# A three-layer attention graph network: layer end and next projection as one pipeline over seven parts of the nodes

### What does this kernel compute?

```python
def _gat_layer(x, src, dst, W, b, a, Wr):
    xl = (x @ W + b).reshape(-1, H, F)          # H = 2, F = 64
    s = jax.nn.leaky_relu(xl[dst] + xl[src], SLOPE)
    logits = jnp.einsum('ehf,hf->eh', s, a)
    m = jax.ops.segment_max(logits, dst, num_segments=N)
    ex = jnp.exp(logits - m[dst])
    denom = jax.ops.segment_sum(ex, dst, num_segments=N)
    alpha = ex / denom[dst]
    out = jax.ops.segment_sum(xl[src] * alpha[:, :, None], dst, num_segments=N)
    out = out + (x @ Wr)[:, None, :]
    out = jax.nn.elu(out)
    return out.mean(axis=1)
...
h = x
for l in range(3):
    h = _gat_layer(h, src, dst, W[l], b[l], attn[l], Wr[l])
```

### What was edited?

The layer end and the projection of the next layer are interleaved over seven parts of the nodes (8, 8, 8, 8, 8, 5 and 4 pairs). The steps of the layer end become one instruction for each part on VectorE, with an exponent for each part on ScalarE, and VectorE also moves the projected rows out of PSUM and adds the bias there (`evict`), in place of three bias matmuls and a ScalarE copy. A pair's product is two matmuls over 64 partitions each, in place of one over a block-diagonal tile of 128. Transposes read `h` directly; the scaling by 1/2 and the subtraction of 1 move into the ScalarE copy after them. Four buffers hold rows for the table in place of two. `acc` is cleared in parts by ScalarE, for the first layer by VectorE ahead of the projection. Weights and bias of the next layer are loaded at the start of the pass, and the bias is spread over 128 partitions by the transfer. Projection code is unrolled, and the last layer stands outside the loop.

```diff
-        hs = sb("hs", [P, 2, 2 * D])
         hT = sb("hT", [P, 2, P])
-        wcat = sb("wcat", [P, 2, HF + D])
-        brow = sb("brow", [1, HF])
-        bias_rest = sb("bias_rest", [1, HF])
-        bias_parts = sb("bias_parts", [1, 3, HF], BF16)
-        xl32 = sb("xl32", [P, 2, 2, HF])
+        wcat = sb("wcat", [P, HF + D])
+        bias_all = sb("bias_all", [P, HF])
+        zero = sb("zero", [P, 1])
+        xl32 = sb("xl32", [P, 4, 2, HF])
...
-        ps_y = [banks[2 + i][:, 0:2 * (HF + D)].rearrange("p (a f) -> p a f", a=2) for i in range(2)]
-        weights_loaded, a_ready, bias_split = sem("weights_loaded"), sem("a_ready"), sem("bias_split")
+        ps_y = [[banks[2 + 2 * i + a][:, 0:HF + D] for a in range(2)] for i in range(2)]
...
+        ENDS = [8, 16, 24, 32, 40, 45, 49]
+        PARTS = len(ENDS)
+        assert ENDS[-1] == PAIRS
...
+        av = acc[:, 0:WINDOWS * HEADS * (D + 1)].rearrange("p (w h f) -> p w h f", w=WINDOWS, h=HEADS)
+        num = av[:, :, :, 0:D]
+        low = ring[:, :, :, :].rearrange("p a s f -> p (a s f)")[:, 0:WINDOWS * HF].rearrange("p (w h f) -> p w h f", w=WINDOWS, h=HEADS)
+        hv = h[:, :].rearrange("p (w f) -> p w f", f=D)
...
+            def load_weights(l):
                 for a in range(2):
                     half = slice(a * D, a * D + D)
-                    sp.dma_start(wcat[half, a, 0:HF], W[bass.ds(l, 1)].rearrange("l d f -> (l d) f")).then_inc(weights_loaded, 16)
-                    sp.dma_start(wcat[half, a, HF:HF + D], Wr[bass.ds(l, 1)].rearrange("l d f -> (l d) f")).then_inc(weights_loaded, 16)
-                sp.dma_start(brow[0:1, :], bias[bass.ds(l, 1), :]).then_inc(weights_loaded, 16)
+                    sp.dma_start(wcat[half, 0:HF], W[bass.ds(l, 1)].rearrange("l d f -> (l d) f")).then_inc(weights_loaded, 16)
+                    sp.dma_start(wcat[half, HF:HF + D], Wr[bass.ds(l, 1)].rearrange("l d f -> (l d) f")).then_inc(weights_loaded, 16)
+                sp.dma_start(bias_all[:, :], bias[bass.ds(l, 1), :].to_broadcast([P, HF])).then_inc(weights_loaded, 16)
                 with nc.allow_non_contiguous_dma(reason="128 numbers, one for each lane"):
                     sp.dma_start(acol[:, 0:1], attn[bass.ds(l, 1)].rearrange("l h f -> (h f) l")).then_inc(weights_loaded, 16)
 
-                def store(j, b):
+            def store_table(l):
+                for j in range(PAIRS):
                     sp.wait_ge(xl_ready, l * PAIRS + j + 1)
-                    sp.dma_start(table[bass.ds(j * 2 * P, 2 * P), :].rearrange("(a p) f -> p a f", a=2),
-                                 xl32[:, b, :, :]).then_inc(stored[b], 16)
-                store(0, 0)
-                with sp.Fori(0, PAIRS // 2) as n:
-                    store(n * 2 + 1, 1)
-                    store(n * 2 + 2, 0)
-                sp.wait_ge(stored[0], (l + 1) * (16 * (PAIRS // 2 + 1)))
-                sp.sem_inc(k["begun"], 1)
-                sp.wait_ge(stored[1], (l + 1) * (16 * (PAIRS // 2)))
-                sp.sem_inc(k["begun"], 1)
+                    sp.sem_inc(k["begun"], 1)
+                    sp.dma_start(table[j * 2 * P:j * 2 * P + 2 * P, :].rearrange("(a p) f -> p a f", a=2),
+                                 xl32[:, j % 4, :, :]).then_inc(stored[j % 4], 16)
...
+            def layer(l, more):
+                for b in range(4):
+                    sp.wait_ge(stored[b], (l + 1) * stores_in(b))
+                    sp.sem_inc(k["begun"], 1)
+                if more:
+                    sp.wait_ge(a_ready, l * 2 + 2)
+                    sp.sem_inc(k["begun"], 1)
+                    sp.wait_ge(y_ready, (l + 1) * (2 * PAIRS))
+                    sp.sem_inc(k["begun"], 1)
+                    load_weights(l + 1)
...
+            load_weights(0)
+            store_table(0)
+            with sp.Fori(0, LAYERS - 1) as l:
+                layer(l, True)
+                store_table(l + 1)
+            layer(LAYERS - 1, False)
...
-            with pe.Fori(0, LAYERS) as l:
-                def turn(j, b):
-                    pe.wait_ge(hs_ready, l * PAIRS + j + 1)
-                    nc.tensor.transpose(ps_hT[b], hs[:, b, :], k["ident"][:, :]).then_inc(hT_ps, 1)
-                def project(j, b, first):
+            def project(l, fresh):
+                def turn(j):
+                    if not fresh and (j == 0 or part_of(j) != part_of(j - 1)):
+                        pe.wait_ge(node_done, (l - 1) * PARTS + part_of(j) + 1)
+                    if j >= 2:
+                        pe.wait_ge(hT_ready, l * PAIRS + j - 1)
+                    pe.sem_inc(k["begun"], 1)
+                    nc.tensor.transpose(ps_hT[j % 2], pair(j), k["ident"][:, :]).then_inc(hT_ps, 1)
+                pe.wait_ge(weights_loaded, l * 96 + 96)
+                turn(0)
+                turn(1)
+                for j in range(PAIRS):
                     pe.wait_ge(hT_ready, l * PAIRS + j + 1)
-                    if not first:
+                    if j >= 2:
                         pe.wait_ge(y_kept, l * PAIRS + j - 1)
-                    for part in range(3):
-                        nc.tensor.matmul(ps_y[b][:, :, 0:HF], k["ones_bf"][0:1, :],
-                                         bias_parts[0:1, part:part + 1, :].to_broadcast([1, 2, HF]), start=(part == 0), stop=False, **ONE)
-                    nc.tensor.matmul(ps_y[b][:, :, :], hT[:, b, :], wcat[:, :, :], start=False, stop=True, **ONE).then_inc(y_ready, 1)
-                pe.wait_ge(weights_loaded, l * 96 + 96)
-                pe.wait_ge(bias_split, l * 4 + 4)
-                turn(0, 0)
-                turn(1, 1)
-                for j in range(2):
-                    project(j, j, True)
-                    turn(j + 2, j)
-                with pe.Fori(1, PAIRS // 2 - 1) as n:
-                    for b in range(2):
-                        project(n * 2 + b, b, False)
-                        turn(n * 2 + (b + 2), b)
-                project(PAIRS - 3, 0, False)
-                turn(PAIRS - 1, 0)
-                project(PAIRS - 2, 1, False)
-                project(PAIRS - 1, 0, False)
+                    for a in range(2):
+                        half = slice(a * D, a * D + D)
+                        nc.tensor.matmul(ps_y[j % 2][a], hT[half, j % 2, :], wcat[half, :], start=True, stop=True).then_inc(y_ready, 1)
+                    if j + 2 < PAIRS:
+                        turn(j + 2)
                 pe.wait_ge(a_ready, l * 2 + 2)
+                pe.sem_inc(k["begun"], 1)
...
+            project(0, True)
+            with pe.Fori(0, LAYERS - 1) as l:
+                layer(l)
+                project(l + 1, False)
+            layer(LAYERS - 1)
...
-            with act.Fori(0, LAYERS) as l:
-                def rows(j, b, first):
-                    if not first:
-                        act.wait_ge(hT_ps, l * PAIRS + j - 1)
-                    nc.scalar.activation(hs[:, b, :], h[:, bass.ds(j * (2 * D), 2 * D)], ACT.Copy).then_inc(hs_ready, 1)
-                def turned(j, b, first):
-                    act.wait_ge(hT_ps, l * PAIRS + j + 1)
-                    if not first:
-                        act.wait_ge(y_ready, l * PAIRS + j - 1)
-                    nc.scalar.activation(hT[:, b, :], ps_hT[b], ACT.Copy).then_inc(hT_ready, 1)
-                def keep(j, b, first):
-                    act.wait_ge(y_ready, l * PAIRS + j + 1)
-                    if not first:
-                        count = PAIRS // 2 + 1 if b == 0 else PAIRS // 2
-                        act.wait_ge(stored[b], l * (16 * count) + (j // 2) * 16)
-                    nc.scalar.activation(xl32[:, b, :, :], ps_y[b][:, :, 0:HF], ACT.Copy).then_inc(xl_ready, 1)
-                    nc.scalar.activation(h[:, bass.ds(j * (2 * D), 2 * D)].rearrange("p (a f) -> p a f", a=2),
-                                         ps_y[b][:, :, HF:HF + D], ACT.Copy).then_inc(y_kept, 1)
-                act.wait_ge(node_done, l + 1)
-                rows(0, 0, True)
-                turned(0, 0, True)
-                rows(1, 1, True)
-                turned(1, 1, True)
-                for j in range(2):
-                    rows(j + 2, j, False)
-                    keep(j, j, True)
-                    turned(j + 2, j, False)
-                with act.Fori(1, PAIRS // 2 - 1) as n:
-                    for b in range(2):
-                        rows(n * 2 + (b + 2), b, False)
-                        keep(n * 2 + b, b, False)
-                        turned(n * 2 + (b + 2), b, False)
-                rows(PAIRS - 1, 0, False)
-                keep(PAIRS - 3, 0, False)
-                turned(PAIRS - 1, 0, False)
-                keep(PAIRS - 2, 1, False)
-                keep(PAIRS - 1, 0, False)
+            def turned(l, j, fresh):
+                act.wait_ge(hT_ps, l * PAIRS + j + 1)
+                if j >= 2:
+                    act.wait_ge(y_ready, l * (2 * PAIRS) + 2 * (j - 1))
+                if fresh:
```

(238 more changed lines are left out.)

18 lines of the change are left out of this document (8 added, 10 removed).

### What does the profiler show before the change?

The page is one execution under the profiler, slowest core; times in us unless marked ns, Lnnn a source line. Parts: engine busy times, 40 slices in busy tenths (PEclk is TensorE's granted clock), DMA queues, the critical chain, the costliest instruction groups (busy, mean ns, idle before and its releaser), DMA issues. The chain is left out here.

```text
span 8981.3 us, 221554 instructions
## 1 busy us (share of the span) xinstructions
PE 6435.6 (72%) x46814; PEld 5371.3 (60%) x46815; DVE 5755.6 (64%) x19515; ACT 2993.2 (33%) x10153; POOL 5924.6 (66%) x6281
## 2 busy tenths in 40 slices
PE   5788888888578888888768888889865344444443
PEld 2677777777267777777627777777752333333333
DVE  2577787887367787888827777788875233333334
ACT  1444444444244444444334444444433000000000
POOL 0677777775077777777417777777740777777775
PEclk5899999999599999999859999999987555555555
DMA  2344444443144444444214444444426111111111
GB/s 82 105 111 110 112 113 114 115 116 93 36 109 111 111 112 113 114 114 116 79 50 109 111 112 112 113 114 115 115 64 248 28 26 26 26 26 26 26 26 33
DMA packets 1048960, 806.43 MB, mean 90 GB/s; under 512 B 235924, under 2 KB 934628, under 8 KB 1047768
## 3 DMA queue, kind: packets, MB, share of 16 engines
q1 hardware_dynamic: 831300, 428.69, 16.5%
q0 software_dynamic: 200704, 360.13, 16.4%
q10 hardware_dynamic: 15764, 4.80, 0.2%
HBM read 713.71 MB, written 79.13 MB: 88 GB/s over the span
## 5 line engine op out<-in xcount | busy, mean ns | idle before, releaser
L847 POOL DMA_INDIRECT ring<-table,index x4692 | 4433.0, 945 | 2089.4 <-issue 1349.1
L1490 POOL DMA_INDIRECT rows<-rel_table,index x1564 | 1475.7, 944 | 624.0 <-issue 375.4
L1575 PE MATMUL bank<-rows,hot_r 128*128 x3328 | 817.1, 427 | 1150.8 <-POOLq L1480 1107.8
L1155 DVE TENSOR_TENSOR acc<-acc,bank 128x130 f32 x4992 | 1422.5, 285 | 282.4 <-PE bank L941 49.5
L941 PE MATMUL bank<-msg,ring 128*128 128x130 f32 x9984 | 1474.0, 288 | 58.6 <-DVE acc L1155 51.8
L1575 PEld LDWEIGHTS bank<-rows,hot_r 128*128 128x128 f32 x3328 | 741.0, 328 | 1227.5 <-issue 1227.5
L1037 ACT ACTIVATE xs<-ring 128x128 f32 x4992 | 1130.7, 298 | 1024.4 <-POOLq L837 868.1
L924 PE MATMUL bank<-zl,slide 128*32 128x128 f32 x9984 | 1351.0, 279 | 0.0
L911 PE MATMUL bank<-hotT,xlw 128*128 128x128 f32 x9984 | 1351.0, 279 | 0.0
L1078 ACT ACTIVATE zl<-bank 128x512 f32<-128x512 f32 x1248 | 745.1, 597 | 1790.1 <-PE bank L911 1736.4
L941 PEld LDWEIGHTS bank<-msg,ring 128*128 128x128 f32 x9984 | 1258.9, 193 | 101.1 <-DVE acc L1155 84.0
(11 more groups left out here) (206 smaller groups left out, 4205.2 us busy)
## 6 DMA issues: line engine op xcount, KB each, us to landing
xlw<-table SPq DMA_DIRECT2D x4992, 64.0 KB
ring<-table,index POOLq DMA_INDIRECT x4692
rel_table<-prod SPq DMA_DIRECT2D x98, 512.0 KB, 3.3
rows<-rel_table,index POOLq DMA_INDIRECT x1564
table<-xl SPq DMA_DIRECT2D x147, 128.0 KB, 1.8
mask_in<-masks SPq DMA_DIRECT2D x624, 24.1 KB
link_in<-chains SPq DMA_DIRECT2D x312, 0.5 KB
masks<-mask SPq DMA_DIRECT2D x1, 2509.0 KB
```

What stands on the lines that cost most here:

```text
L847: nc.gpsimd.indirect_dma_start(tiles[:, q % RING * GROUP + s, :], None, table, bass.IndirectOffsetOnAxis(ap=index[:, q * GROUP + s:q * GRO ...
L1155: nc.vector.tensor_tensor(a, a, ps_s[s // 2][:, s % 2, :, :].rearrange("p h f -> p (h f)"), ALU.add).then_inc(acc_done, 1)
L1490: nc.gpsimd.indirect_dma_start(rows[:, q % RING * GROUP + s, :], None, rel_table, bass.IndirectOffsetOnAxis(ap=index[:, q * GROUP + s:q * ...
L1575: done = nc.tensor.matmul(ps_s[i % 4][:, s, :], hot[:, i, s, :], rows[:, bass.ds(ats[s], 1), :].rearrange("p a f -> p (a f)"), start=True, ...
```

### What were the times without the change?

| | |
|---|---|
| time, median of 3 runs | 8986.63 us (8985.12 to 8987.88) |
| the profiled execution's own time | 8983.36 us |
| its span | 8981.3 us |
| busy: PE, DVE, ACT, POOL | 6435.6, 5755.6, 2993.2, 5924.6 us |
| mean granted clock of TensorE | 0.83 |

### What did the forecast say?

Boundaries were put at 125 us, with TensorE's 96 us of pairs beside VectorE's 87. Gains of 160 (two boundaries), 26 (layer 0's projection) and 9 (last layer end) sum to 195 us, giving 8792 us, between 8742 and 8842.

### Did it help?

New time over old: 0.9706, so faster.

The changed kernel takes 8721.6 us (median; 8720.8 to 8724.5), against 8986.9 us for the kernel before: a ratio of 0.9706, with a 95% interval of 0.9689 to 0.9722, or 265 us less. The forecast was 8792 us, between 8742 and 8842, so the kernel became faster by more than the range allowed.

What follows compares the result with a forecast made beforehand.

Steps and rivals of the forecast that it cites:

- the price of a pair: Projection on TensorE: 1.95 us a pair in place of 2.54, 96 us for 49, at the same clock.
- That the time between the last addition and the next gather is on the path, and that the pass stays: Layer boundaries: 205.5 us between last addition into acc and next gather is on the path; pass, led by gathers' issue, stays.
- TensorE sets the pace of the projection: Old projection: TensorE busy 125 of 146 us at granted clock 0.50, one pair each 2.54 us.
- "Two products of 192 columns have as many" columns, so the product stays at its price: Projection pair: splitting the product keeps its 1.65 us, two passes over 384 columns; only the bias matmuls' 0.82 us go.
- Layer 0's projection: Projection before the first gather: gains 29 us less 3 for the clearing ahead of it, 26 us.
- Side by side at a boundary: Each of two boundaries: 20 + 100 + 5 for the last store, 125 us, a gain of 80.
- VectorE's share: Boundary: VectorE keeps some 55 us of layer end, gains 49 evictions at about 0.65 us (32 us), 87 us in all.
- The last layer end: After the last layer: loses 12 us of VectorE idle time, mostly the exponent, pays for its parts; gain about 9 us.
- "If TensorE's clock rises, the gain nears 240 us": TensorE's clock: if it rises in the denser stream, the gain nears 240 us.
- The way to the other side: Unrolled code and four-engine waits: pair 4 us, boundaries 220 us, layer 0's projection 200, then 9075 us; slower given 0.02.

### Why the direction was right and the size too small

The main cause of the 265 us is the shorter pair of the projection: TensorE repeats one each 1.345 us in place of 2.54. With everything else as in the changed kernel, putting the three one-row bias matmuls and the product over all 128 rows back makes a pair 2.43 us and the kernel 145 us longer. The other 117 us come from the new arrangement around TensorE. All kernels of this table run the projection at one TensorE clock (0.50), so they can be compared. The first step keeps TensorE's old matmuls (the block-diagonal product and three one-row matmuls a pair) in the new arrangement; the second splits the product into two 64-row halves (in two PSUM banks, with the one-row matmuls as six of half the columns); the third drops the one-row matmuls and is the changed kernel. The times are in us:

| kernel | start to first gather | boundary 0 to 1 | boundary 1 to 2 | last layer end | span against the one above |
|---|---|---|---|---|---|
| before | 243.1 | 205.5 | 205.5 | 84.1 | |
| new arrangement, old matmuls | 240.8 | 152.5 | 152.3 | 76.7 | -117 |
| and half-row products | 224.1 | 136.1 | 135.3 | 76.9 | -48 |
| and no bias matmuls (the change) | 188.9 | 106.1 | 105.7 | 76.5 | -97 |

The bias taken off TensorE gives 97 us (35 in layer 0, 30 at each boundary), the half-row products 48 (17 in each of three projections). The new arrangement gives 53 us at each boundary and 7 at the last layer end. It is more than running the layer end beside the projection: the weights come early too, where the kernel before had 6.9 us of loads and bias splitting between `h` and its first transpose, and 3.8 us of VectorE work (clearing `wcat` and scaling `h`) left the layer end. The parts alone can be priced beside the short pair only: with the layer end and projection one after the other again, the changed kernel takes 67 us more, 30 to 31 of them at each boundary. Steps overlap, so their sizes depend on the order in which they are made; the pair's pace is the largest in either order. Taken first, it gives an estimated 172 us: the 54 measured in layer 0, and 49 x (2.54 - 1.345) = 59 at each boundary.

The forecast was 70 us short, 195 against 265 us, and the step that failed is the price of a pair: 0.6 us too much for each of 147, or 89 us, of which some 24 were hidden by TensorE's waits at the boundaries, forecast too low.

Point by point:

- **That the time between the last addition and the next gather is on the path, and that the pass stays: right.** Outside the projections and layer ends nothing changed by over 1 us. A pass took 2009 to 2012 us in all eight kernels.
- **TensorE sets the pace of the projection: right.** It is busy 30.00 of 30 us in layer 0's projection before and after. The bias matmuls put back into the changed kernel lengthen a pair from 1.345 to 2.09 us, by 0.74 us. The forecast saw records of 0.82 us and let their loss shorten a pair by 0.59 us only (2.54 to 1.95).
- **"Two products of 192 columns have as many" columns, so the product stays at its price: wrong, and this step failed.** The forecast took 1.95 us a pair, 96 us for 49; measured were 1.345 us, 66 us. The two halves use different rows of the array and run at the same time: their matmuls start within 0.01 us of each other. The four matmul records of a pair take 1.01 us, and 1.65 us once both products use the same 64 rows, which costs 78 us of kernel time. Of the miss of 0.6 us a pair, 0.34 is this overlap: with the clock equal and the bias matmuls in both kernels, one product over 128 rows makes a pair of 2.43 us and two half-row products one of 2.09 us. (The product itself gets 0.48 us shorter, 1.42 to 0.94 from its start to the next matmul, and the step from the transpose to it 0.13 us longer, 0.27 to 0.40.) Another 0.15 us is the bias matmuls taken at 0.59 in place of 0.74 us, and 0.11 us came with the new arrangement, in which the same matmuls repeat each 2.43 us and not 2.54. The Trainium skill, in "TensorE: Matmul & The Clock Gate", section "Why this matters for your kernels", says that matmuls of few rows in distinct row groups run concurrently, and that a single one over 32 rows takes as long as one over 128. The traces agree with the first (starts within 0.01 us, 1.01 against 1.65 us), and for 64 rows with the second: at this clock a pass of 192 columns over 64 rows goes each 0.32 us when both use the same rows, and one of 384 columns over 128 rows each 0.64 us.
- **Layer 0's projection, 26 us forecast and 54 measured.** The pair's pace explains it: 49 x (1.95 - 1.345) = 30 us, less 2.3 us that clearing `acc` ahead of the projection took beyond the 3 us forecast for it. TensorE stood idle for 5.3 us there before the third product, while VectorE's clearing of 10.8 us held up the first evictions.
- **Side by side at a boundary, 125 us forecast and 106 measured.** The form of the sum held. The first product comes after 19.1 us (forecast: first eviction after 20). Then come 66 us of pairs where 96 were put, 16 us of waits, not allowed for beyond 4 us, and 4.7 us for the last store. The waits come mostly where ScalarE does an exponent and a clearing of 1.9 us each while TensorE needs its turned tile: up to 3.0 us a time. So 30 us too much for the pairs stood against 12 us too little for the waits.
- **VectorE's share: too high, without effect.** Two evictions start 0.21 us apart and a pair of them takes about 0.4 us, not 0.65. VectorE is busy 80.8 of the first boundary's 106 us, and was put at 87.
- **The last layer end: right** (7.6 us against 9).
- **"If TensorE's clock rises, the gain nears 240 us": it did not rise, and the gain was larger all the same.** The projection ran at 0.50 (the 1.2 GHz level) before and after.
- **The way to the other side (unrolled code and waits between four engines make a pair 4 us long) did not happen.** Unrolled and without stalls, a pair repeats every 1.345 us.

What the forecast had no thought of is that the kernel before had its clock held down in the projection by the one-row bias matmuls beside the 128-row product. The kernel before without its bias matmuls, and with nothing else changed, takes 8820 us: 167 us less, of which 0.74 x 147 = 109 us are their own time. Its clock in layer 0's projection is 1.00 in place of 0.50. The change removed them too, but with its half-row products the clock is 0.50; with one product over 128 rows in their place the clock there is 1.00, a pair takes 1.03 us and the kernel 8702 us, 19 us less than the changed one. Of these, 13 us are in layer 0 and 3 to 4 at each boundary, where VectorE is the busiest engine (81 of 102 us).

### What carries over to other kernels?

Price a pair of small matmuls by the rows they use as well as by their columns: on disjoint halves of the rows two of them take little more than one, on the same half they add up (0.94 us and 1.58 us here, from the first to the matmul behind both). Before splitting a full-row matmul, look at the granted clock of the stretch with each form, as the full-row form at 1.00 can beat two half-row ones at 0.50, as it did in layer 0 here (1.03 against 1.345 us a pair). The same holds for a bias added by one-row matmuls: taking them out of the kernel before gave 167 us, where their own time was 109. When a stage is overlapped with another, build the sum as start-up, pace of the bound engine and waits, and look for the waits where another engine has its long instructions.

### What did the runs show of the hardware that was not expected?

TensorE's granted clock in a steady projection, by the matmuls in it, with the busy time of TensorE in the same 30 us (135 to 165 us of each trace, in layer 0's projection):

| matmuls of a pair besides the transpose | granted clock | PE busy, us of 30 | pair, us |
|---|---|---|---|
| one 128-row product and three one-row bf16 matmuls (before) | 0.50 | 30.00 | 2.54 |
| the same in the new arrangement | 0.50 | 30.00 | 2.43 |
| one 128-row product (old arrangement) | 1.00 | 21.87 | 1.41 |
| one 128-row product (new arrangement) | 1.00 | 26.95 | 1.03 |
| two 64-row products, different halves (the change) | 0.50 | 30.00 | 1.345 |
| two 64-row products, same half | 0.50 | 30.00 | 1.98 |
| two 64-row products and six one-row bf16 matmuls | 0.50 | 30.00 | 2.09 |

So the stretches in which TensorE was busy without a gap ran at 1.2 GHz, and the two with gaps at 2.4 GHz. The changed kernel's had no gap for 62 us (123 to 185 us), and stayed at 0.50 all along. The Trainium skill, in "TensorE: Matmul & The Clock Gate", section "Part 1: The HAM clock gate (the "warmup" mystery)", has the clock depend on how busy TensorE has been; by these rows its busy time alone does not tell the level. What the two stretches at 1.00 have in common is that there are neither one-row nor half-row matmuls in them. That the one-row matmuls bring the clock down beside a 128-row product is shown, with nothing else changed, in the old arrangement (1.00 to 0.50) and in the new one (1.00 to 0.50); in exchanging the 128-row product for half-row ones, the PSUM banks changed too. Why such matmuls leave the clock at the lower level was not tried further. Half-row products do not always go with the lower level: in the relations' stage of the kernel before, products of 64 rows and 512 columns ran at 0.96 from 6815 to 6950 us, with TensorE busy for 110.9 of the 135 us; what differs there was not tried either.
